# Decoder layer on one core: the attention weights as the stationary operand of the mixing matmuls, and a new order of every engine's step

## The chip, the cores and the metric

The kernel runs on one core of a Trainium2 chip. The metric is the device time of one execution in microseconds. Its five engines are named as in the profile: PE is the matmul engine (PEld its weight loads), DVE the vector engine, ACT the scalar engine, POOL the general one, and SP the queue that issues most DMAs.

## The reference, cut to what matters

One pre-norm decoder layer over x of shape (128 batches, 64 tokens, 128 features), all in float32: causal self-attention with rotation and a distance decay, cross-attention on a context of the same shape, and a gated feed-forward. Both attentions have 16 heads of 8 features.

```python
attn = jax.nn.softmax(scores, axis=-1)                 # per batch and head: 64 x 64
out = jnp.einsum('bhqk,bhkd->bhqd', attn, v)           # 64 x 8 per head
out = jnp.transpose(out, (0, 2, 1, 3)).reshape(b, n, d)
return out @ Wo.T                                      # 128 x 128 projection
```

The change bears on these lines: the sum that the softmax divides by, the product with v, and what stands between it and the projection.

## The kernel before, in words

Two batches are one pair of 128 tokens, and there are 64 pairs. Each engine has its own program, a loop over 72 steps. In step t an engine calls its stage functions in an order written out by hand, each for the pair `at(lag)`, which is pair t - lag; a stage whose pair does not exist is left out. Semaphores tie the engines together. So the order of calls in each `step` function is the order in which that engine's queue runs, and nothing passes anything else on the same engine.

The path of one pair through an attention (A is self, B is cross; `s` is either) is as follows.

- PE turns the normalized input (`turn_self`, `turn_cross`), ACT copies it from PSUM, PE multiplies it by the weights (`self_qkv`, `cross_qkv`), and DVE rotates it (`rotate`) or adds a bias (`add_qk_bias`).
- ACT and POOL split queries and keys in two float16 parts in slots (`self_high`, `cross_high`, `split_low`, `cross_low`), ACT copies the values (`take_values`, L501 to L511), and PE turns the slots (`turn_slots`). ACT copies them (`take_stacked`), and SP spreads the keys into `key_diag` by four DMAs (`spread_keys`).
- PE makes scores with queries as rows (`scores`, in 32x64 tiles of the array, and `self_mask`), DVE takes the largest of each row (`maximum`), POOL splits it, PE turns it (`turn_max`), ACT copies it (`take_shift`). PE makes the scores again with keys as rows (`scoresT_first`, `scoresT_rest`) and adds the shift, and ACT takes the exponent (`exponent`) into `probs`: 128 partitions are two heads x 64 keys, and the columns are 8 head pairs x 2 batches x 64 queries.
- `sum_weights` (L936) multiplies `probs` by a constant of ones: 8 matmuls, 32 stationary columns (the ones), 128 moving columns. `mix` (L947) multiplies it by the values: 16 matmuls, 32 stationary columns (the values, padded with zeros) and 64 moving columns. Both use four column tiles of the array, and the result is already turned: features are rows, tokens are columns. All of this is float32, and one float32 matmul leaves two records, each with a weight load of its own.
- DVE takes the reciprocal of the 128x128 sums (`invert`, L746) and multiplies (`scale_mixed`, L751) into `mixedT`, and PE projects it (`project`, L960) into bank 1 of the scores. DVE adds that to x (`add_residual`, L757).

`scores(s, p)` waits for the `add_residual` of the pair ahead of it, because the projection stands where the new scores are written:

```python
pe.wait_ge(s.stacked_ready, index(p, 1))
if p.first >= 1:
    pe.wait_ge(s.x_updated, index(p))          # L879, L880
```

In the order before, PE calls `project(B)`, `turn_cross`, `scoresT_rest(A)` and then `scores(B)` (L1005 to L1008).

The feed-forward is `turn_ffn`, `gate_up` and `down` on PE, with `ffn_tanh` and `hidden_high` on ACT, `ffn_gated`, `ffn_hidden` and `ffn_residual` on DVE and `hidden_low` on POOL. A row of the profile at L808 is any matmul (the helper `mm`); which it is is told by its operands.

Of the kernel before, what the change touches and what calls it, by code (L numbers as in the profile page):

```python
# [19 lines left out]
TOK = 2 * SEQ  # L20
# [27 lines left out]
def constants():  # L48
# [10 lines left out]
    ones = np.zeros((2, SEQ, 2, 4, DH), np.float32)  # L59
    for h2 in range(2):  # L60
        for i in range(2):
            ones[h2, :, i, 2 * i + h2] = 1
    freq = np.float32(np.pi) ** (np.float32(1) - np.arange(0, DH, 2, dtype=np.float32) / np.float32(DH))
    def packed(dt, *parts):
# [9 lines left out]
        "c_float": packed(F32, k[:, None] * freq[None, :], k[:, None], ones.reshape(128, 2 * 4 * DH)),  # L74
# [8 lines left out]
def build(nc, a, out):  # L83
# [4 lines left out]
    with ExitStack() as ctx:  # L88
# [9 lines left out]
        c_float = sb("c_float", [128, DH // 2 + 1 + 2 * 4 * DH])  # L98
        angle, kpos = c_float[:, 0:DH // 2], c_float[:, DH // 2:DH // 2 + 1]
        ones = c_float[:, DH // 2 + 1:].rearrange("p (i m) -> p i m", i=2)  # L100
# [75 lines left out]
        def attention_state(n, bank, score_bank):  # L176
# [9 lines left out]
            s.values = sb(f"{n}_values", [128, 2, 8, 4, 2 * DH])  # L186
# [4 lines left out]
            s.inv_sum = sb(f"{n}_inv_sum", [128, TOK])  # L191
# [21 lines left out]
            s.sums_ready = sem(f"{n}_sums_ready")  # L213
            s.inv_sum_ready = sem(f"{n}_inv_sum_ready")
            s.mixedT_ready = sem(f"{n}_mixedT_ready")
# [69 lines left out]

        def slot_block(s, u, a):
            return s.slots[:, u, a * BLOCK:a * BLOCK + HEADS * SLOT]
# [14 lines left out]
        def _(sp):  # L302
# [42 lines left out]
            def step(at):  # L345

                spread_keys(B, at(3))
                store(at(7))
                load_context(at(0))
                spread_keys(A, at(0))  # L350

# [5 lines left out]
        def _(pool):  # L357
# [4 lines left out]
            pool.wait_ge(self_values_cleared, 1)  # L362
            pool.memset(A.key_diag[:].bitcast(F32), 0.0).then_inc(self_cleared, 1)
            pool.memset(B.shift[:], 0.0)
            pool.memset(B.values[:], 0.0).then_inc(cross_slots_cleared, 1)
            pool.wait_ge(cross_slots_cleared, 1)
# [81 lines left out]
            def step(at):  # L448

                split_low(at(1))  # L450
                inverse_deviation(at(0))
                split_max(A, at(2))
                normalize_cross(at(3))
                split_self(at(0))
                normalize_ffn(at(6))
                split_ffn(at(6))
                split_max(B, at(4))
                hidden_low(at(7))
                add_out_bias(at(4))
                cross_low(at(3))  # L460
                add_rotation(at(0))

            run(step, {4: lambda: pool.wait_ge(out_bias_ready, 1)})
# [3 lines left out]
        def _(act):  # L467
# [32 lines left out]
            @for_live_pairs  # L500
            def take_values(s, p):  # L501


                if p.first >= 2:
                    act.wait_ge(s.mixed_ready, index(p, -1))
                v = s.lin[:, 2 * D:3 * D].rearrange("p (j i t d) -> p j i t d", i=2, t=2, d=DH)
                for b in range(2):
                    for t in range(2):
                        last = act.activation(s.values[SEQ * t:SEQ * (t + 1), p.u, 4 * b:4 * b + 4, 0:4:3, t * DH:(t + 1) * DH],  # L509
                                              v[SEQ * b:SEQ * (b + 1), :, :, t, :], ACT.Copy, scale=1 / W_SCALE if s.causal else 1.0)  # L510
                last.then_inc(s.values_ready, 1)  # L511
# [34 lines left out]
            @for_live_pairs  # L546
            def take_stacked(s, p):
# [22 lines left out]
            def step(at):  # L570

                self_high(at(1))
                turn_ffn_in(at(7))
                take_stacked(B, at(4))
                self_values(at(1))
                ffn_tanh(at(7))
                take_shift(A, at(2))
                take_stacked(A, at(1))
                turn_cross_in(at(3))
                exponent(A, at(2))  # L580
                turn_self_in(at(0))
                hidden_high(at(7))
                take_shift(B, at(4))
                cross_high(at(3))
                cross_values(at(3))
                exponent(B, at(4))

# [4 lines left out]
        def _(dve):  # L592
# [188 lines left out]
            def step(at):  # L781

                all_moments_after_first(at(0))
                maximum(A, at(2))
                invert(B, at(5))
                scale_mixed(B, at(5))
                normalize_self(at(0))
                ffn_gated(at(7))
                add_residual(B, at(5))
                ffn_hidden(at(7))  # L790
                maximum(B, at(4))
                add_qk_bias(at(3))
                invert(A, at(2))
                scale_mixed(A, at(2))
                rotate(at(0))
                add_residual(A, at(2))
                ffn_residual(at(7))

            run(step, {1: spread_value_bias, 2: add_up_out_bias, 3: late_setup})
# [3 lines left out]
        def _(pe):  # L803
# [132 lines left out]
            def sum_weights(s, p):  # L936


                pe.wait_ge(s.probs_ready, index(p, 1))
                for i in range(2):  # L940
                    for j in range(4):
                        hp = 2 * j + i
                        last = mm(s.scores[32 * j:32 * j + 32, 1, 0:TOK], ones[:, i, :], s.probs[:, hp * TOK:(hp + 1) * TOK], i == 0)
                last.then_inc(s.sums_ready, 1)

            @for_live_pairs
            def mix(s, p):  # L947

                pe.wait_ge(s.probs_ready, index(p, 1))
                for i in range(2):  # L950
                    for b in range(2):
                        for j in range(4):
                            hp = 2 * j + i
                            v = s.values[:, p.u, 4 * b + j, 2 * i:2 * i + 2, :].rearrange("p c d -> p (c d)")
                            last = mm(s.scores[32 * j:32 * j + 32, 0, SEQ * b:SEQ * (b + 1)], v,
                                      s.probs[:, hp * TOK + b * SEQ:hp * TOK + (b + 1) * SEQ], i == 0 and b == 0)
                last.then_inc(s.mixed_ready, 1)

# [35 lines left out]
            def step(at):  # L994

                scores(A, at(2))
                turn_ffn(at(7))
                self_mask(at(2))
                sum_weights(B, at(5))
                gate_up(at(7))  # L1000
                mix(B, at(5))
                scoresT_first(A, at(2))
                turn_max(A, at(2))
                turn_slots(A, at(1))
                project(B, w_cross_out, at(5))  # L1005
                turn_cross(at(3))
                scoresT_rest(A, at(2))
                scores(B, at(4))  # L1008
                turn_self(at(0))
                cross_qkv(at(3))  # L1010
                sum_weights(A, at(2))
                mix(A, at(2))
                turn_max(B, at(4))
                scoresT_first(B, at(4))
                self_qkv(at(0))
                scoresT_rest(B, at(4))
                project(A, w_self_out, at(2))
                down(at(7))
                turn_slots(B, at(3))
# [37 lines left out]
```

## Time and profile before

| what | value |
|---|---|
| runs of the kernel | 712.72, 713.37, 721.03 us; median 713.37 |
| the profiled execution, its own time | 712.84 us |
| its span, first to last instruction | 711.1 us |
| busy: PE, PEld, DVE, ACT, POOL | 659.0, 547.4, 576.8, 564.9, 512.4 us |
| mean granted clock of TensorE, as a share of full speed | 0.978 |
| instructions on PE | 18370 matmuls, as many weight loads |

The profiled execution stands 0.5 us under the median, and its span leaves 1.7 us of its own time outside. In the timeline, a row merges instructions of one line and shape; its first number is the start in us, its second how long it lasts in all, and rows of PE overlap because matmuls are pipelined. From the start of one row to the start of the next is what the group costs the engine.

### The profile page before, as it was taken

The numbers are of one execution on the slowest core, as the hardware profiler recorded it, in microseconds if no ns is written. First come the engines' busy times: TensorE is split into PE (matmuls) and PEld (weight loads), VectorE is DVE, ScalarE is ACT, GpSimd is POOL, SyncE is SP. The second block draws the span as 40 slices with busy tenths as digits, with TensorE's granted clock in tenths as the row PEclk, the third lists the DMA queues.
The fourth block names the chain that finished last, engine by engine and source line by source line (L and its number), as shares of the span: only waits on it lengthen the run. The fifth ranks groups of instructions, "written<-read, shape, count | busy, mean of one in ns | idle before, by whom it ended". The sixth has DMA issues, their size and how long they took to land.

```text
span 711.1 us, 43576 instructions
## 1 busy us (share of the span) xinstructions
PE 659.0 (93%) x18370; PEld 547.4 (77%) x18370; DVE 576.8 (81%) x1464; ACT 564.9 (79%) x1351; POOL 512.4 (72%) x983
## 2 busy tenths in 40 slices
PE   1678999999999999999999999999999999999863
PEld 0467888887888888888788888888888888888752
DVE  6447888888888888888888888888888888888742
ACT  4358888888888888988898889888888888888641
POOL 5346778777777777777777777778777777777642
PEclk9999999999999999999999999999999999999965
DMA  5433122222222222222222222222222222222100
GB/s 157 117 86 83 34 47 47 44 39 43 48 38 44 43 49 42 37 44 48 42 39 44 48 41 42 42 48 45 45 36 46 48 42 38 42 47 46 30 17 12
DMA packets 167762, 34.33 MB, mean 48 GB/s; under 512 B 142096, under 2 KB 167056, under 8 KB 167568
## 3 DMA queue, kind: packets, MB, share of 16 engines
q1 hardware_dynamic: 167136, 31.34, 22.3%
q8 instruction: 146, 2.39, 1.5%
q14 instruction: 48, 0.39, 0.2%
q10 hardware_dynamic: 432, 0.21, 0.1%
HBM read 10.53 MB, written 4.19 MB: 21 GB/s over the span
## 4 chain that ended last, share of the span: by engine, by line
PE 78%; ACT 5%; DMA 4%; SPq 4%; issue 3%; DVE 2%; POOL 2%; POOLq 0%; DVEq 0%; ACTq 0%
PE psum L808 66%; PE psum L862 7%; PE psum L814 3%; SPq L332 3%; DMA self_key_diag<-self_stacked 2%; DMA cross_key_diag<-cross_stacked 1%; ACT cross_probs L544 1%; ACT cross_values L509 1%; PE psum L830 1%; DMA w_int<-in_w_int 1%; PE psum L831 1%; ACT cross_stacked L552 1%; ACT cross_slots L497 1%; ACT self_slots L497 1%; POOL rstd L375 1%
## 5 line engine op out<-in xcount | busy, mean ns | idle before, releaser
L743 DVE TENSOR_REDUCE cross_max_wide<-psum 128x16 f32<-128x1024 f32 x64 | 78.4, 1225 | 36.3 <-PE psum L808 36.3
L397 POOL TENSOR_TENSOR self_slots<-rot,self_slots 128x256 f16<-128x256 f32 x64 | 43.2, 675 | 52.0 <-ACT self_slots L497 52.0
L743 DVE TENSOR_REDUCE self_max_wide<-psum 128x16 f32<-128x1024 f32 x64 | 78.2, 1222 | 2.5 <-PE psum L808 0.7
L552 ACT ACTIVATE self_stacked<-psum 128x1024 f16<-128x1024 f16 x64 | 65.5, 1023 | 17.0 <-PE psum L862 17.0
L544 ACT ACTIVATE cross_probs<-psum 128x1024 f32<-128x1024 f32 x64 | 65.5, 1024 | 5.0 <-PE psum L808 3.4
L544 ACT ACTIVATE self_probs<-psum 128x1024 f32<-128x1024 f32 x64 | 65.5, 1024 | 1.6 <-PE psum L808 1.4
L446 POOL TENSOR_TENSOR ffn_hidden<-ffn_hidden 128x384 f16<-128x384 f32 x64 | 58.5, 914 | 10.1 <-ACT ffn_hidden L568 10.1
L375 POOL TENSOR_TENSOR rstd<-var_eps,minus_half 128x3 f32<-128x3 f32 x70 | 61.6, 880 | 5.5
L552 ACT ACTIVATE cross_stacked<-psum 128x1024 f16<-128x1024 f16 x64 | 65.2, 1018 | 0.0
L748 DVE RECIPROCAL self_inv_sum<-psum 128x128 f32<-128x128 f32 x64 | 61.3, 957 | 4.7 <-PE psum L808 4.7
L385 POOL TENSOR_TENSOR rot<-rot_a,rot_b 128x256 f32<-128x256 f32 x64 | 46.5, 727 | 24.3 <-DVE rot_b L726 17.6
L748 DVE RECIPROCAL cross_inv_sum<-psum 128x128 f32<-128x128 f32 x64 | 60.7, 948 | 2.0 <-PE psum L808 2.0
L808 PE MATMUL psum<-self_stacked,self_key_diag 128*128 128x64 f16 x1024 | 52.9, 196 | 8.0 <-DVE self_max_wide L743 6.1
L539 ACT ACTIVATE cross_shift<-psum 64x64 bf16<-64x64 f32 x64 | 13.9, 217 | 55.0 <-PE psum L808 55.0
L509 ACT ACTIVATE self_values<-psum 64x64 f32<-64x64 f32 x256 | 55.4, 216 | 2.2
L808 PE MATMUL psum<-ffn_inputT,w_in 128*128 128x128 f16 x768 | 55.9, 224 | 1.0 <-ACT ffn_inputT L491 1.0
L808 PE MATMUL psum<-w_both,cross_inputsT 128*128 128x128 f32 (+1 forms) x256 | 56.7, 344 | 0.0
L509 ACT ACTIVATE cross_values<-psum 64x64 f32<-64x64 f32 x256 | 54.9, 214 | 2.2
L808 PEld LDWEIGHTS psum<-self_stacked,self_key_diag 128*128 128x128 f16 x1024 | 43.4, 99 | 16.6 <-DVE self_max_wide L743 7.5
L808 PEld LDWEIGHTS psum<-ffn_inputT,w_in 128*128 128x128 f16 x768 | 44.6, 100 | 14.0 <-issue 12.3
L808 PE MATMUL psum<-cross_stacked,cross_key_diag 128*128 128x64 f16 x1024 | 51.5, 194 | 1.8 <-DMA cross_key_diag<-cross_stacked 1.2
L441 POOL TENSOR_TENSOR cross_slots<-cross_qk,cross_slots 128x256 f16<-128x256 f32 x64 | 43.0, 672 | 14.1 <-ACT cross_slots L497 9.3
(131 smaller groups left out, 2017.9 us busy)
## 6 DMA issues: line engine op xcount, KB each, us to landing
self_key_diag<-self_stacked SPq DMA_DIRECT2D x256, 32.0 KB, 2.3
cross_key_diag<-cross_stacked SPq DMA_DIRECT2D x256, 32.0 KB, 2.0
context<-in_ctx SPq DMA_DIRECT2D x64, 64.0 KB, 2.9
out_x<-x_all SPq DMA_DIRECT2D x64, 64.0 KB, 3.0
x_all<-in_x SPq DMA_DIRECT2D x3, 896.0 KB, 5.5
x_all<-in_x SPq DMA_DIRECT2D x1, 832.0 KB, 5.0
w_int<-in_w_int SPq DMA_DIRECT2D x1, 576.0 KB, 6.4
w_both<-in_w_both SPq DMA_DIRECT2D x2, 256.0 KB, 4.3
```

The lines of the kernel that those rows point to most:

```text
L375: pool.tensor_tensor(rstd[:, t.u], var_eps[:], minus_half[:].broadcast_to([128, 3]), ALU.pow).then_inc(rstd_ready, 1)
L385: pool.tensor_tensor(rot[:].rearrange("p a h d -> p (a h d)"), rot_a[:].rearrange("p a b -> p (a b)"), rot_b[:].rearrange("p a b -> p (a b ...
L397: pool.tensor_tensor(low_slots(A, p.u)[:, :, :, 0:DH], rot[:], high_slots(A, p.u)[:, :, :, 0:DH], ALU.subtract).then_inc(A.low_ready, 1)
L441: pool.tensor_tensor(low_slots(B, p.u)[:, :, :, 0:DH], cross_qk[:], high_slots(B, p.u)[:, :, :, 0:DH], ALU.subtract).then_inc(B.low_ready, 1)
L446: pool.tensor_tensor(F.hidden16[:, 1], F.hidden[:], F.hidden16[:, 0], ALU.subtract).then_inc(F.hidden_low, 1)
L509: last = act.activation(s.values[SEQ * t:SEQ * (t + 1), p.u, 4 * b:4 * b + 4, 0:4:3, t * DH:(t + 1) * DH], v[SEQ * b:SEQ * (b + 1), :, :, ...
L544: act.activation(s.probs[:].rearrange("p (b n) -> p b n", b=2), s.scores, ACT.Exp, scale=SCORE_SCALE).then_inc(s.probs_ready, 1)
L552: act.activation(s.stacked[:, p.u].rearrange("p a n -> p (a n)"), s.lin.bitcast(F16), ACT.Copy).then_inc(s.stacked_ready, 1)
L743: dve.tensor_reduce(s.neg_max, s.scores.rearrange("p b (h k) -> p (b h) k", k=SEQ), AX.X, ALU.max, negate=True).then_inc(s.max_ready, 1)
L748: dve.reciprocal(s.inv_sum[:], s.scores[:, 1, 0:TOK]).then_inc(s.inv_sum_ready, 1)
L808: return pe.matmul(o, lhsT, rhs, start=start, stop=True, skip_group_check=True)
L862: last = pe.transpose(turned[:, at:at + TOK], slot_block(s, p.u, a)[:, g * TOK:(g + 1) * TOK], ident16[:])
```

## The change

- `sum_weights` and the constant of ones are gone. The values have a ninth column for each head, a one, in blocks of two heads for each batch: `values` is [128, 2, 8 head pairs, 2 batches, 2 heads, 9], zero where key partition and head do not match.
- `mix` takes 64 columns of `probs` (one batch, one head pair) as the stationary operand and 18 columns of values as the moving one: 16 float32 matmuls in two column tiles of 64. The result has tokens as rows, and each head's sum beside its 8 features.
- `invert` takes the reciprocal of 128x16 sums instead of 128x128. `scale_mixed` multiplies by it, spread over each head, into a new tile `mixed`. PE turns that (`turn_mixed`, one float32 transpose), ACT copies it (`take_mixed`, 128x128) to `mixedT`, and `project` is as before.
- The steps of all five programs have another order, with other lags. On PE `self_qkv`, `project(A)`, `scoresT_rest(B)`, `turn_slots(B)` and `down` are called one step later and in its first third; `project(B)`, `turn_cross`, `scores(B)` now follow each other directly.
- POOL has four small memsets more at the start (the ones), and the two setup calls of DVE come a step later.

```diff
 def take_values(s, p):
-                v = s.lin[:, 2 * D:3 * D].rearrange("p (j i t d) -> p j i t d", i=2, t=2, d=DH)
+                v = s.lin[:, 2 * D:3 * D].rearrange("p (n t d) -> p n t d", t=2, d=DH)
...
+                        last = act.activation(s.values[SEQ * t:SEQ * (t + 1), p.u, :, b, t, 0:DH], v[SEQ * b:SEQ * (b + 1), :, t, :], ACT.Copy, scale=1 / W_SCALE if s.causal else 1.0)
+            def take_mixed(s, p):
+                act.wait_ge(s.mixed_turned, index(p, 1))
+                act.activation(s.mixedT[:], turned_mixture(s), ACT.Copy).then_inc(s.mixedT_ready, 1)
 def invert(s, p):
-                dve.wait_ge(s.sums_ready, index(p, 1))
-                dve.reciprocal(s.inv_sum[:], s.scores[:, 1, 0:TOK]).then_inc(s.inv_sum_ready, 1)
+                dve.wait_ge(s.mixed_ready, index(p, 1))
+                dve.reciprocal(s.inv_sum[:], mixed_and_sums(s)[:, :, DH]).then_inc(s.inv_sum_ready, 1)
 def scale_mixed(s, p):
-                dve.wait_ge(s.mixed_ready, index(p, 1))
                 dve.wait_ge(s.inv_sum_ready, index(p, 1))
-                dve.tensor_tensor(s.mixedT[:], s.scores[:, 0, 0:TOK], s.inv_sum[:], ALU.mult).then_inc(s.mixedT_ready, 1)
+                dve.tensor_tensor(s.mixed[:].rearrange("p (h d) -> p h d", d=DH), mixed_and_sums(s)[:, :, 0:DH],
+                                  s.inv_sum[:].unsqueeze(2).broadcast_to([128, HEADS, DH]), ALU.mult).then_inc(s.mixed_scaled, 1)
-            def sum_weights(s, p):
...
 def mix(s, p):
+                for hp in range(HPAIRS):
                     for b in range(2):
+                        at = hp * TOK + b * SEQ
+                        last = mm(s.scores[SEQ * b:SEQ * (b + 1), 0, hp * 2 * (DH + 1):(hp + 1) * 2 * (DH + 1)], s.probs[:, at:at + SEQ],
+                                  s.values[:, p.u, hp, b].rearrange("p t c -> p (t c)"), hp == 0)
+            def turn_mixed(s, p):
+                pe.wait_ge(s.mixed_scaled, index(p, 1))
+                pe.transpose(turned_mixture(s), s.mixed[:], ident[:]).then_inc(s.mixed_turned, 1)
```

The order of the steps after the change, lag in brackets:

```
SP    spread_keys A(0), load_context(1), store(6), spread_keys B(2)
POOL  cross_low(4), add_out_bias(5), inverse_deviation(0), add_rotation(1), split_max A(2), normalize_ffn(6),
      normalize_cross(3), split_low(1), split_self(0), split_ffn(6), split_max B(4), hidden_low(7)
ACT   take_mixed A(2), turn_self_in(0), cross_high(3), cross_values(3), exponent B(4), turn_ffn_in(6),
      take_stacked B(3), self_high(0), take_shift A(1), ffn_tanh(6), take_mixed B(4), self_values(0),
      exponent A(1), turn_cross_in(2), hidden_high(6), take_stacked A(0), take_shift B(3)
DVE   invert B(6), normalize_self(1), scale_mixed B(6), ffn_gated(8), add_residual B(6), ffn_hidden(8),
      maximum B(5), invert A(3), scale_mixed A(3), add_qk_bias(4), ffn_residual(8), add_residual A(3),
      all_moments_after_first(0), rotate(1), maximum A(2)
PE    down(8), project A(3), scoresT_rest B(5), self_qkv(1), scores A(2), turn_ffn(7), self_mask(2),
      turn_slots B(4), mix B(5), gate_up(7), turn_max A(2), scoresT_first A(2), turn_mixed B(5),
      scoresT_rest A(2), project B(5), turn_cross(3), scores B(4), turn_slots A(1), mix A(2),
      cross_qkv(3), turn_max B(4), turn_mixed A(2), turn_self(0), scoresT_first B(4)
```

## Rows read from the trace of the kernel before

**Rows 1.** The page: span, busy time of PE, chain that ended last by engine

```profile
span 711.1 us, 43576 instructions
...
PE 659.0 (93%) x18370; PEld 547.4 (77%) x18370; DVE 576.8 (81%) x1464; ACT 564.9 (79%) x1351; POOL 512.4 (72%) x983
...
PE 78%; ACT 5%; DMA 4%; SPq 4%; issue 3%; DVE 2%; POOL 2%; POOLq 0%; DVEq 0%; ACTq 0%
```

**Rows 2.** Timeline of PE over one step, 370 to 381 us: start, length, group

```profile
370.24 0.65 PE L808 MATMUL psum<-cross_probs,cross_values 128*32 128x64 f32 x32
370.82 0.41 PE L808 MATMUL psum<-self_stacked,self_key_diag 128*128 128x64 f16 x8
371.06 0.22 PE L808 MATMUL psum<-c_bfloat,self_max_wide 128*128 128x64 bf16 x2
...
371.57 0.46 PE L808 MATMUL psum<-w_both,cross_mixedT 128*128 128x128 f32 x2
371.87 0.27 PE L830 MATMUL psum<-ident,cross_normed 128*128 128x128 f32 x1
...
372.09 0.40 PE L808 MATMUL psum<-self_stacked,self_key_diag 128*128 128x64 f16 x8
...
373.26 0.28 PE L814 MATMUL psum<-ident,self_split 128*128 128x128 f16 x2
373.38 0.87 PE L808 MATMUL psum<-w_both,cross_inputsT 128*128 128x128 f32 x4
374.18 0.65 PE L808 MATMUL psum<-self_probs,c_float 128*32 128x128 f32 x16
374.65 0.63 PE L808 MATMUL psum<-self_probs,self_values 128*32 128x64 f32 x32
375.21 0.23 PE L808 MATMUL psum<-c_bfloat,cross_max_wide 128*128 128x64 bf16 x2
...
378.25 0.28 PE L814 MATMUL psum<-ident,ffn_split 128*128 128x128 f16 x2
378.47 0.41 PE L808 MATMUL psum<-c_bfloat 32*64 32x256 bf16 x8
378.81 0.65 PE L808 MATMUL psum<-cross_probs,c_float 128*32 128x128 f32 x16
379.39 0.84 PE L808 MATMUL psum<-ffn_inputT,w_in 128*128 128x128 f16 x12
380.16 0.65 PE L808 MATMUL psum<-cross_probs,cross_values 128*32 128x64 f32 x32
```

**Rows 3.** Groups of PE's weight loads by form: busy us, mean ns

```profile
L808 PEld LDWEIGHTS psum<-w_both,cross_inputsT 128*128 128x128 f32 x256 | 34.2, 194 | 0.1
L808 PEld LDWEIGHTS psum<-cross_probs,cross_values 128*32 128x32 f32 x2048 | 32.3, 110 | 7.7 <-issue 1.4
```

**Rows 4.** Chain that ended last, in the tail: `project(B)`, its residual, then `scores(B)`

```profile
672.14 0.50 PE psum L808 x2
...
672.67 0.30 DVE x_all L761
672.97 0.14 issue
673.11 0.48 PE psum L808 x32
```

**Rows 5.** Timeline of ACT in the same step

```profile
369.83 0.90 ACT L509 ACTIVATE self_values<-psum 64x64 f32<-64x64 f32 x4
370.76 0.49 ACT L560 ACTIVATE ffn_tanh<-psum 128x384 f32<-128x384 f32 x1
371.32 0.22 ACT L539 ACTIVATE self_shift<-psum 64x64 bf16<-64x64 f32 x1
...
372.99 1.02 ACT L544 ACTIVATE self_probs<-psum 128x1024 f32<-128x1024 f32 x1
```

**Rows 6.** Chain that ended last, in the ramp: a reciprocal ahead of the rotation

```profile
41.85 0.97 DVE self_inv_sum L748
```

More of the change, by code:

```diff
@@ L73, in constants @@
     return {
[L74 removed]
+        "c_float": packed(F32, k[:, None] * freq[None, :], k[:, None]),
         "c_eye": np.eye(128, dtype=np.float32),
@@ L458, in step @@
                 hidden_low(at(7))
[L459 to L463, printed above, removed]
+            run(step, {5: lambda: pool.wait_ge(out_bias_ready, 1)})
         @block.scalar
@@ L570, in step @@
             def step(at):
[L572 to L580, printed above, removed]
+                take_mixed(A, at(2))
                 turn_self_in(at(0))
-                hidden_high(at(7))
-                take_shift(B, at(4))
                 cross_high(at(3))
@@ L586, in step @@
                 exponent(B, at(4))
+                turn_ffn_in(at(6))
+                take_stacked(B, at(3))
+                self_high(at(0))
+                take_shift(A, at(1))
+                ffn_tanh(at(6))
+                take_mixed(B, at(4))
+                self_values(at(0))
+                exponent(A, at(1))
+                turn_cross_in(at(2))
+                hidden_high(at(6))
+                take_stacked(A, at(0))
+                take_shift(B, at(3))
             run(step, {3: lambda: act.wait_ge(cross_slots_cleared, 2)})
@@ L781, in step @@
             def step(at):
+                invert(B, at(6))
+                normalize_self(at(1))
+                scale_mixed(B, at(6))
+                ffn_gated(at(8))
+                add_residual(B, at(6))
+                ffn_hidden(at(8))
+                maximum(B, at(5))
+                invert(A, at(3))
+                scale_mixed(A, at(3))
+                add_qk_bias(at(4))
+                ffn_residual(at(8))
+                add_residual(A, at(3))
                 all_moments_after_first(at(0))
+                rotate(at(1))
                 maximum(A, at(2))
[L785 to L799, printed above, removed]
+            run(step, {2: spread_value_bias, 3: add_up_out_bias, 4: late_setup})
         @block.tensor
@@ L994, in step @@
             def step(at):
+                down(at(8))
+                project(A, w_self_out, at(3))
+                scoresT_rest(B, at(5))
+                self_qkv(at(1))
                 scores(A, at(2))
@@ L998, in step @@
                 self_mask(at(2))
-                sum_weights(B, at(5))
+                turn_slots(B, at(4))
+                mix(B, at(5))
                 gate_up(at(7))
-                mix(B, at(5))
+                turn_max(A, at(2))
                 scoresT_first(A, at(2))
-                turn_max(A, at(2))
-                turn_slots(A, at(1))
+                turn_mixed(B, at(5))
+                scoresT_rest(A, at(2))
                 project(B, w_cross_out, at(5))
                 turn_cross(at(3))
-                scoresT_rest(A, at(2))
                 scores(B, at(4))
+                turn_slots(A, at(1))
+                mix(A, at(2))
+                cross_qkv(at(3))
+                turn_max(B, at(4))
+                turn_mixed(A, at(2))
                 turn_self(at(0))
[L1010 to L1013, printed above, removed]
                 scoresT_first(B, at(4))
[L1015 to L1019, printed above, removed]
             run(step, {2: project_value_bias, 3: cross_waits, 7: ffn_waits})
```

65 lines of the change are left out of this document (31 added, 34 removed).

## The prediction

> **What bounds the kernel now.** I read the page first: PE is busy for 659.0 of 711.1 us, more than any other engine, and 78% of the chain that ended last is PE's [rows 1]. A share does not say that PE is the limit in every part of the step, so the next view is PE's timeline over one step. The same group, `mix(B)`, starts at 370.24 and again at 380.16, so a step lasts 9.92 us, and in this window each row of PE starts before the one above it has ended: PE never waits [rows 2]. What a step costs is therefore the sum of what its PE groups cost from start to start, and a microsecond taken from DVE or ACT is worth nothing there. Of 711.1 us, 64 such steps make 635; the rest is the start, the ramp of the first pairs, the drain, and scattered short waits.
>
> So two questions decide. What does PE's work sum up to after the change, and does the new order still have every input ready when PE gets to it?
>
> **PE's work, part by part.**
>
> Removed, the sums. `sum_weights(A)` costs 374.65 - 374.18 = 0.47 us, `sum_weights(B)` 379.39 - 378.81 = 0.58 [rows 2]. Together -1.05 us a step. The longer one holds a change of the array's tiling: the same two transposes cost 0.12 before a group of whole-array matmuls (373.26 to 373.38) and 0.22 before one in tiles (378.25 to 378.47), so a switch costs some 0.10 [rows 2]. The step has eleven switches before and ten after; the one saved is inside the 0.58.
>
> Rebuilt, the mix. Before it costs 0.58 (B, 370.24 to 370.82) and 0.56 (A, 374.65 to 375.21), each with the switch out of tiles. Its 32 records run in rounds of four tiles, eight rounds, (0.56 - 0.10)/8 = 0.057 us a round. The sums took 0.47/4 = 0.12 a round with twice the columns: both are bound by the moving columns, some 0.055 for 64. After the change a round moves 18 columns, some 0.016. But its weight load has 64 columns instead of 32. From the two float32 loads, (194 - 110)/(128 - 32) = 0.875 ns a column [rows 3]: 32 columns cost 0.028, hidden under 0.055 before, and 64 cost 0.056, hidden under nothing after. There are 16 matmuls of two records in two tiles, so each tile makes 16 loads, one after the other: 16 x 0.056 = 0.90, and with the switch 1.0 us. Lower bound: the loads would be hidden or faster, and the moving columns alone bind, 16 x 0.016 + 0.10 = 0.35. Upper bound: the two tiles' loads do not overlap, 32 x 0.056 + 0.10 = 1.9. I take 1.0, as four tiles' loads evidently overlap before: eight rounds of four loads of 0.028 would need 0.90 if one went after the other, and the whole group takes 0.56 [rows 2, 3]. Two mixes: 2.0 - 1.14 = +0.86.
>
> The skill speaks against this form. The Trainium skill, TensorEngine Tiling (Array Packing), section Performance Considerations, advises to swap the operands and use column tiling when the moving operand has few columns, with four tiles at 32 and two at 64. With 18 moving columns the old form, values stationary, is the one it asks for. By that factor of two alone a mix would cost 2 x 0.57 = 1.14 instead of 1.0, and the sum below would rise by 0.28 a step, 18 us.
>
> Added, `turn_mixed`. One float32 transpose costs (372.09 - 371.87)/2 = 0.11 [rows 2]. Both new ones come behind or among short float16 matmuls that hide little of their load, so I take 0.14 (0.11 to 0.20): +0.28 for two. `cross_qkv` now starts on an array just drained, with a 128-column load in the open, +0.03 at most.
>
> PE's sum: -1.05 + 0.86 + 0.28 + 0.03 = +0.12. The change takes as much from PE as it gives: 9.92 becomes 10.04. With the mix's ends and the transposes' it is 8.7 to 12.
>
> **The other engines.** DVE loses most: a reciprocal of 128 columns takes 0.97 in its place in the ramp [rows 6]; one of 16 columns takes between 0.12 (in proportion) and 0.97, and I take 0.2. ACT gains two copies of 128 columns: between the 0.22 of 64 columns and the 0.49 of 384 [rows 5], 0.27 each. ACT was busy for 564.9/64 = 8.8 a step at most, now 9.3; POOL is unchanged. None passes PE's 10.0. The four memsets and the smaller constant are on no path that I can price: 0 to 0.5 us once.
>
> **Does the order still feed PE?** Here the new order moves things closer. I follow three places where PE waits for a round trip.
>
> First, `project(B)`, `turn_cross`, `scores(B)`. The scores wait for the residual of the projection just made (L880). From the start of `project(B)` PE's own work is 0.30 for the projection (371.57 to 371.87) and 0.22 + 0.10 for `turn_cross` with its switch: 0.62 [rows 2]. The round trip is measured in the drain, where the two stand as close: from 672.14, projection 0.50, DVE 0.30, and PE starts `scores(B)` at 673.11, 0.97 in all; with the projection's first load hidden, 0.46 instead of 0.50, it is 0.93 [rows 2, 4]. PE waits 0.93 - 0.62 = 0.31. Before, `scoresT_rest(A)`, from 372.09 on, stood between and covered it. Behind the wait stand `turn_slots(A)`, `mix(A)` and all the rest of the step, and they are late by as much. Bounds: 0 if `scores(B)` were late anyway, 0.5 if DVE still sits in `ffn_gated`.
>
> Second, `turn_max(A)`, `scoresT_first(A)`, `turn_mixed(B)`, `scoresT_rest(A)`. PE's own work is 0.06 + 0.24 + 0.14 = 0.44; the round trip over `take_shift` is 0.23 for the two matmuls (as `turn_max(B)` at 375.21), ACT 0.22 and some 0.05 to pass it on: 0.50 [rows 2, 5]. PE waits 0.06. Before, `turn_slots(A)`, `project(B)` and `turn_cross` stood between.
>
> Third, `turn_max(A)` to `mix(A)` over ACT's queue: `take_shift`, `ffn_tanh`, `take_mixed(B)`, `self_values`, `exponent(A)`. That is 0.23 + 0.12 + 0.39 + 0.17 + 0.90 + 1.07 = 2.9 us, each copy some 0.10 less than its row, since the next starts before it ends [rows 5]. PE's own work between is 2.7 us. It would wait 0.2, but the two waits above lie in the same stretch and already make it 0.37 later. So this adds nothing now; it would bind if the first wait were absent, and then costs 0.2.
>
> Elsewhere I find slack: `invert(B)`, `scale_mixed(B)` reach `turn_mixed(B)` about when PE does, with `gate_up` (0.77, 379.39 to 380.16) as the cover; without it 0.7 us would be open.
>
> Waits: 0.31 + 0.06 = 0.37 (0.2 to 0.6). The step comes to 10.04 + 0.37 = 10.41, +0.49. The step length holds for about 60 of the steps; the ramp and drain have their own chains.
>
> **Ramp and drain.** In the ramp PE has little work, and the loop over `rotate`, the slots and the next pair's input sets the pace. There `invert(A)` with its 0.97 stood ahead of `rotate` [rows 6], and now is 0.2 and elsewhere: four steps by 0.8 to 1.2, say -4 us (0 to -10). The pipeline is shorter by 0.2 of a step (`self_qkv` to `down`), -2. A few of the scattered waits now fall into waits that are there anyway, -1.
>
> **Sum.** Against the profiled execution's own 712.84: + 60 x 0.49 = +29.4, -4 -2 -1 = -7, which makes 735.2. The median of the runs is 0.5 above it: 735.7. I say 736.
>
> **Rivals.**
>
> (a) The order feeds PE after all. `scores(B)` or its residual come otherwise than I paired them, and only PE's sum counts: 60 x 0.12 = +7, less 7 for the ramp, 713. For it: before, nothing in a step made PE wait [rows 2], and DVE is much freer. Against it: rows 4 show the round trip at 0.97 with nothing else in the way. The price of the cover is 18 to 22 us. Chance 0.30.
>
> (b) The weight loads do not bind, and the change does on PE what it is built for. Each mix costs 0.35: the step falls by 1.3, to 9.1 with the waits; ACT's 9.3 is then the bound, the step is 9.3 to 9.5, and the time is 713 - 60 x 0.5 - 7 = 676. It decides from the point where a 64-column load costs under some 0.03. For it: nothing in the trace before shows a load of 64 float32 columns. Against it: the two measured loads lie on one line by columns [rows 3]. This is the rival on the other side. Chance 0.05.
>
> (c) The loads of the two tiles go one after the other: 1.9 a mix, +1.8 a step more, 736 + 60 x 1.8 = 844. Against it stand the four overlapping tiles of rows 2. The Trainium skill, TensorE: Matmul & The Clock Gate, Part 3 (What overlaps and what doesn't), says that a weight load overlaps matmuls in flight only when the row group differs, and here all tiles share their rows. By that rule this rival would hold; the rows contradict it for tiles of 32 columns. Chance 0.03.
>
> (d) A further queue becomes the bound. `take_stacked(A)` to `scoresT_first(A)`, over four DMAs of SP, now has under 6 us, and ACT's third chain adds its 0.2: the step is 10.7, 60 x 0.78 - 7 = +40, 753. Chance 0.12.
>
> **How the numbers follow.** The forecast has 0.50, the rivals 0.30, 0.05, 0.03, 0.12. About 2% is what a measurement of this kernel can tell from no change; that is 699 to 728. The forecast's own range is 722 to 752 (step +0.25 to +0.75), of which some 0.06 of chance lies under 728; rival (a) is almost all within 2%, with 0.04 over. So faster 0.05, same 0.32, slower 0.63. The range must reach rival (a) for the most part and (d) wholly: 708 to 760. It leaves out (b), (c) and the lower tail of (a).
>
> **What would show it.** In the profile after: `mix` records with 64 stationary columns, two close together and then 0.056 to the next two, 1.0 us in all; weight loads some 28 ns longer than the 110 of 32 columns; `scores(B)` waiting on DVE's residual L761 in every step, by 0.3; a step of 10.4; DVE's reciprocal at 0.2. The prediction is wrong if PE's timeline has no wait ahead of `scores(B)`, or if `mix` starts to its follower in 0.5 or in 1.9.

## The result, and the profile after

| | before | after |
|---|---|---|
| runs, median | 716.02 us (4 runs, 712.72 to 721.03) | 741.67 us (4 runs, 739.27 to 744.34) |
| ratio | | 1.0339, 95% interval 1.0291 to 1.0387: slower |
| profiled execution, its span | 712.84, 711.1 | 739.27, 737.4 |

The forecast was 736, range 708 to 760. The page of the kernel after, busy times and the chain that ended last, against [rows 1]:

```profile
span 737.4 us, 39741 instructions
...
PE 677.3 (92%) x16450; PEld 571.7 (78%) x16450; DVE 497.1 (67%) x1464; ACT 582.7 (79%) x1479; POOL 509.5 (69%) x987
...
PE 87%; DVE 5%; issue 3%; ACT 2%; POOL 1%; DMA 1%; SPq 0%; POOLq 0%; DVEq 0%; ACTq 0%
```

DVE's 80 us less did not shorten the kernel. PE has 1920 matmuls fewer and is busy 18 us longer: fewer instructions is not less work. One step of PE's timeline after, against [rows 2], from `mix(B)` to `mix(B)`:

```profile
369.89 1.11 PE L823 MATMUL psum<-cross_values,cross_probs 128*64 128x18 f32 x32
370.94 0.84 PE L823 MATMUL psum<-ffn_inputT,w_in 128*128 128x128 f16 x12
...
371.91 0.31 PE L964 MATMUL psum<-ident,cross_mixed 128*128 128x128 f32 x1
372.15 0.41 PE L823 MATMUL psum<-self_stacked,self_key_diag 128*128 128x64 f16 x8
...
372.86 0.47 PE L823 MATMUL psum<-w_both,cross_mixedT 128*128 128x128 f32 x2
373.16 0.27 PE L845 MATMUL psum<-ident,cross_normed 128*128 128x128 f32 x1
373.27 0.27 PE L846 MATMUL psum<-ident,context 128*128 128x128 f32 x1
373.80 0.44 PE L823 MATMUL psum<-cross_stacked 32*64 32x64 f16 x32 [0.26 <-DVE x_all L776]
374.18 0.62 PE L877 MATMUL psum<-ident,self_slots 128*128 128x128 f16 x8
374.73 1.11 PE L823 MATMUL psum<-self_values,self_probs 128*64 128x18 f32 x32
375.77 0.92 PE L823 MATMUL psum<-w_both,cross_inputsT 128*128 128x128 f32 x4
376.53 0.22 PE L823 MATMUL psum<-c_bfloat,cross_max_wide 128*128 128x64 bf16 x2
376.59 0.31 PE L964 MATMUL psum<-ident,self_mixed 128*128 128x128 f32 x1
376.74 0.28 PE L829 MATMUL psum<-ident,self_split 128*128 128x128 f16 x2
...
380.46 1.11 PE L823 MATMUL psum<-cross_values,cross_probs 128*64 128x18 f32 x32
```

The next `mix(B)` starts at 380.46: the step is 10.57 us, against 9.92. Read from start to start, a mix costs 1.05 and 1.04, `turn_mixed` 0.24 (B) and 0.15 (A), and `scores(B)` starts 0.64 behind the start of `turn_cross` at 373.16, where `turn_cross` alone needs 0.31 (0.22 + 0.10 for the change of tiling [rows 2]): PE waits 0.33. The bracket, 0.26, is what the profile shows idle, and names the releaser. The view of waits says how often (16.4 us in 63 waits), and the view by form gives the new instructions' durations:

```profile
PE psum L823 <- DVE x_all L776: 16.4, 63, 0.5
```

```profile
L823 PEld LDWEIGHTS psum<-self_values,self_probs 128*64 128x64 f32 x2048 | 65.9, 139 | 7.2 <-ACT self_probs L552 0.7 <-issue 0.2
...
L557 ACT ACTIVATE self_mixedT<-psum 128x128 f32<-128x128 f32 x64 | 17.7, 277 | 3.6 <-PE psum L964 3.5
...
L763 DVE RECIPROCAL self_inv_sum<-psum 128x16 f32<-128x16 f32 x64 | 16.5, 257 | 31.3 <-PE psum L823 31.3
```

A regular step is not the mean step. The ninth and the 64th `self_qkv` start as follows, first before, then after:

```profile
92.69 0.65 PE L808 MATMUL psum<-w_self,self_inputsT 128*128 128x384 f16 x3
...
647.26 0.65 PE L808 MATMUL psum<-w_self,self_inputsT 128*128 128x384 f16 x3
```

```profile
93.24 0.65 PE L823 MATMUL psum<-w_self,self_inputsT 128*128 128x384 f16 x3
...
674.23 0.65 PE L823 MATMUL psum<-w_self,self_inputsT 128*128 128x384 f16 x3
```

55 steps take 554.57 us before and 580.99 after: 10.08 and 10.56 each. After, mean and regular step agree. Before, the mean is 0.16 above the regular 9.92; 16 of the 55 steps are over 0.1 longer than it. So the step grew by 0.65 where it is regular and by 0.48 on average, and these 55 steps make 26.4 us, where the whole span grew by 26.3. The ramp lost 0.6 and the drain gained 0.7.

### The profile page after: what moved, and what is told of

It is laid out like the page before. It is cut to its first block, busy times and chain, and to the rows that moved or that the text cites. A ratio compares the mean times of both kernels' runs of the same rounds, so it can differ in the third digit from the quotient of the medians.

```text
span 737.4 us, 39741 instructions
## 1 busy us (share of the span) xinstructions
PE 677.3 (92%) x16450; PEld 571.7 (78%) x16450; DVE 497.1 (67%) x1464; ACT 582.7 (79%) x1479; POOL 509.5 (69%) x987
## 4 chain that ended last, share of the span: by engine, by line
PE 87%; DVE 5%; issue 3%; ACT 2%; POOL 1%; DMA 1%; SPq 0%; POOLq 0%; DVEq 0%; ACTq 0%
PE psum L823 73%; PE psum L877 9%; PE psum L829 3%; DVE x_all L776 3%; PE psum L964 2%; POOL ffn_hidden L455 1%; DMA x_all<-in_x 1%; DMA self_key_diag<-self_stacked 1%; DVE cross_max_wide L758 1%; ACT cross_probs L552 0%; DVE self_max_wide L758 0%; ACT self_stacked L565 0%; SPq L335 0%; POOL rstd L384 0%; ACT ffn_tanh L573 0%
## 5 line engine op out<-in xcount | busy, mean ns | idle before, releaser
L823 PE MATMUL psum<-cross_values,cross_probs 128*64 128x18 f32 x2048 | 71.3, 212 | 2.0 <-ACT cross_probs L552 2.0
L781 DVE SCALAR_TENSOR_TENSOR ffn_gated<-ffn_tanh,psum 128x384 f32<-128x384 f32 x64 | 35.5, 554 | 55.3 <-ACT ffn_tanh L573 55.3
L823 PE MATMUL psum<-self_values,self_probs 128*64 128x18 f32 x2048 | 72.3, 214 | 0.3 <-ACT self_probs L552 0.3
L823 PEld LDWEIGHTS psum<-cross_values,cross_probs 128*64 128x64 f32 x2048 | 64.9, 138 | 9.0 <-ACT cross_probs L552 2.6
L823 PEld LDWEIGHTS psum<-self_values,self_probs 128*64 128x64 f32 x2048 | 65.9, 139 | 7.2 <-ACT self_probs L552 0.7
L823 PE MATMUL psum<-w_both,cross_inputsT 128*128 128x128 f32 (+1 forms) x256 | 59.0, 353 | 0.0
L518 ACT ACTIVATE self_values<-psum 64x64 f32<-64x64 f32 x256 | 57.1, 223 | 2.3
L401 POOL TENSOR_TENSOR cross_max_wide<-cross_max_wide 128x16 bf16<-128x16 f32 x64 | 14.0, 218 | 62.4 <-DVE cross_max_wide L758 62.4
L776 DVE TENSOR_TENSOR x_all<-psum,x_all 128x128 f32<-128x128 f32 x128 | 37.3, 292 | 26.4 <-PE psum L823 26.4
L429 POOL TENSOR_SCALAR ffn_normed<-x_all,moments,rstd 128x128 f32<-128x128 f32 x64 | 51.3, 801 | 0.4
```

The source lines that it names most:

```text
L429: pool.tensor_scalar(normed[2][:], x_of(p), moments[:, t.u, 2, 0:1], rstd[:, t.u, 2:3], ALU.subtract, ALU.mult).then_inc(normed_ready[2], 1)
L518: last = act.activation(s.values[SEQ * t:SEQ * (t + 1), p.u, :, b, t, 0:DH], v[SEQ * b:SEQ * (b + 1), :, t, :], ACT.Copy, scale=1 / W_SCAL ...
L776: dve.tensor_tensor(x_of(p), s.scores[:, 1, 0:D], x_of(p), ALU.add).then_inc(s.x_updated, 1)
L781: dve.scalar_tensor_tensor(F.gated[:], F.tanh[:], 1.0, F.gate[:, 0:HIDDEN], ALU.add, ALU.mult).then_inc(F.gated_ready, 1)
L823: return pe.matmul(o, lhsT, rhs, start=start, stop=True, skip_group_check=True)
```

## The experiments

The theory after the result: PE's sum rose by its mixes, bound by the loads of 64 columns, and `scores(B)` waits 0.33 in each step for the residual because its cover is gone; 60 such waits are 20 us. The rival: the wait is only the last of several suppliers, and another takes its place. In the table, the regular step is the median of the 55 distances between starts of `self_qkv`, the mean step their mean. Times are medians; the kernel before has 716.13, 713.02, 712.69 and 715.36 us in the four groups of runs.

| kernel | us | ratio to before | regular, mean step |
|---|---|---|---|
| before | | | 9.93, 10.08 |
| after | 741.67 | 1.0339 [1.0291, 1.0387] | 10.56, 10.56 |
| r1_cover | 741.00 | 1.0336 [1.0305, 1.0368] | 10.59, 10.60 |
| r2_forms_alone | 776.56 | 1.0828 [1.0790, 1.0866] | 11.06, 11.07 |
| r3_order_alone | 728.53 | 1.0161 [1.0131, 1.0192] | 10.38, 10.43 |
| r4_adjacent | 733.81 | 1.0237 [1.0200, 1.0273] | 10.29, 10.42 |
| r5_fed | 733.87 | 1.0313 [1.0257, 1.0369] | 10.26, 10.46 |
| r6_forms_alone2 | 743.33 | 1.0423 [1.0383, 1.0464] | 10.55, 10.56 |
| r7_wide | 742.98 | 1.0417 [1.0378, 1.0456] | 10.61, 10.64 |
| r8_joined | 712.85 | 0.9994 [0.9970, 1.0018] | 9.92, 10.08 |
| r9_joined2 | 705.01 | 0.9896 [0.9874, 0.9918] | 9.89, 9.94 |
| r10_half | 736.02 | 1.0309 [1.0265, 1.0353] | 10.32, 10.53 |
| r11_moves_only | 748.97 | 1.0445 [1.0373, 1.0516] | 10.56, 10.67 |

**r4_adjacent: the cover taken away in the kernel before.**

```diff
+                scoresT_rest(A, at(2))
                 project(B, w_cross_out, at(5))
                 turn_cross(at(3))
-                scoresT_rest(A, at(2))
                 scores(B, at(4))
```

> The kernel before with one call moved: scoresT_rest(A) ahead of project(B), so that project(B), turn_cross, scores(B) follow each other. Theory: one wait of 0.31 us a step ahead of scores(B), step 10.23, 16 to 20 us over the kernel before. Rival (the wait is swallowed by the scattered waits for instructions and data that the kernel before has): under 10 us more.

It cost 17.7 us, and the regular step rose by 0.36. The same wait appears, in the same size, in a kernel that has nothing else of the change (PE's timeline):

```profile
373.39 0.44 PE L808 MATMUL psum<-cross_stacked 32*64 32x64 f16 x32 [0.25 <-DVE x_all L761]
```

So the price of the adjacency is shown by itself: one line of the order, 0.3 to 0.4 us a step.

**r1_cover: the cover given back in the kernel after.**

```diff
                 turn_cross(at(3))
-                scores(B, at(4))
                 turn_slots(A, at(1))
+                scores(B, at(4))
                 mix(A, at(2))
```

> The changed kernel with turn_slots(A) put between turn_cross and scores(B), so that 0.55 us of PE's work covers the residual's round trip. Theory (the wait for the residual costs the step 0.33 us): it goes, a wait of at most 0.1 for exponent(A) comes ahead of mix(A), and the step falls from 10.57 to 10.25 to 10.35 us, 13 to 19 us less than the changed kernel, 722 to 728 us. Rival (ACT's queue or the key DMAs stand right behind that wait): the step stays at 10.5 or more and the time within 4 us of 741.

The theory missed. The residual's wait is gone from the timeline, and the time is the same:

```profile
372.57 0.27 PE L846 MATMUL psum<-ident,context 128*128 128x128 f32 x1
372.90 0.61 PE L877 MATMUL psum<-ident,self_slots 128*128 128x128 f16 x8
373.44 0.44 PE L823 MATMUL psum<-cross_stacked 32*64 32x64 f16 x32
373.86 1.11 PE L823 MATMUL psum<-self_values,self_probs 128*64 128x18 f32 x32
...
376.00 0.40 PE L823 MATMUL psum<-cross_stacked,cross_key_diag 128*128 128x64 f16 x8
376.40 0.51 PE L823 MATMUL psum<-w_down,ffn_hidden 128*128 128x128 f16 x6
```

Two gaps opened, and neither carries a bracket. `turn_slots(A)` starts 0.33 behind the last transpose, which costs 0.11 [rows 2]; `down` starts 0.40 behind a group that costs 0.23 after. The suppliers' timelines show what came just then:

```profile
371.83 0.93 ACT L518 ACTIVATE self_values<-psum 64x64 f32<-64x64 f32 x4
372.79 1.03 ACT L552 ACTIVATE self_probs<-psum 128x1024 f32<-128x1024 f32 x1
```

```profile
375.25 0.22 POOL L401 TENSOR_TENSOR cross_max_wide<-cross_max_wide 128x16 bf16<-128x16 f32 x1 [1.18 <-DVE cross_max_wide L758]
375.43 0.92 POOL L455 TENSOR_TENSOR ffn_hidden<-ffn_hidden 128x384 f16<-128x384 f32 x1
```

`self_values` ends at 372.76, `exponent(A)` at 373.82 with `mix(A)` at 373.86 right behind it, and `hidden_low` ends at 376.35 with `down` at 376.40. `turn_slots(A)` waits for `self_values` by the code; the profile puts its 0.27 of idle time down to "issue", so that this pairing is the least sure of the three. Three suppliers stood behind the wait that was removed, and none of them was visible while it stood.

**r5_fed and r11_moves_only: the suppliers served earlier, with the cover and without.** r5_fed is r1_cover with two more moves; r11_moves_only has the two moves alone.

```diff
 ACT
+                self_values(at(0))
                 take_stacked(B, at(3))
...
 POOL
+                hidden_low(at(7))
                 split_max(B, at(4))
-                hidden_low(at(7))
```

> r1_cover with two calls moved besides: self_values ahead of take_stacked(B) on ACT, where ACT stands idle for 0.5 us, and hidden_low ahead of split_max(B) on POOL. Theory (in r1_cover the covered residual is replaced by three waits: turn_slots(A) for self_values 0.22, mix(A) behind exponent(A) in the same ACT queue, down for hidden_low behind split_max(B) 0.17): these go, the step falls from 10.59 to 10.15 to 10.25 us and the time to 714 to 722. Rival (PE's own sum with the new forms is higher than added up, or the key DMAs bind): step over 10.4, time over 730.

> r5_fed with scores(B) back directly behind turn_cross: the changed kernel with self_values earlier on ACT and hidden_low earlier on POOL, and the residual's round trip open again. Theory (the wait for the residual costs 0.33 on its own once ACT's and POOL's chains are out of the way, and r1_cover gained nothing only because they stood right behind): the step is r5_fed's undisturbed 10.20 plus 0.33 = 10.5, its scattered waits are mostly swallowed, and the time 734 to 741. Rival (the gain of r5_fed came from the two moves alone, the residual is no bound): step at 10.2 to 10.3 and time as r5_fed or less.

An undisturbed step of r5_fed is 10.2 us, as expected (`turn_mixed(B)` starts at 369.89 and again at 380.12); the median of the steps is 10.26, just above it:

```profile
369.89 0.31 PE L964 MATMUL psum<-ident,cross_mixed 128*128 128x128 f32 x1
...
380.12 0.31 PE L964 MATMUL psum<-ident,cross_mixed 128*128 128x128 f32 x1
```

`turn_slots(A)` now starts 0.11 behind the last transpose (371.36 after 371.25), which bears out that it had waited for `self_values`. By the regular step, the cover alone gave nothing (10.59 for 10.56), the moves alone nothing (10.56), both together 0.30. The time missed all the same: r5_fed came out at 733.87, because 22 of its 55 steps are over 0.1 longer than the regular one, and r11_moves_only at 748.97, above what was expected. A new releaser, the DMA of B's keys, stands in the view of waits of each (r5_fed here, then r11_moves_only, where the residual's wait is back as well):

```profile
PE psum L823 <- DMA cross_key_diag<-cross_stacked: 9.5, 16, 0.9
```

```profile
PE psum L823 <- DVE x_all L776: 16.4, 63, 0.5
...
PE psum L823 <- DMA cross_key_diag<-cross_stacked: 3.4, 11, 0.5
```

In both kernels `self_values` now runs ahead of `take_stacked(B)` on ACT and sends it later, and with it the four DMAs of B's keys. The cost of a move includes the DMAs that hang on it: of 55 x 0.30 = 16.5 us, r5_fed lost 9.5 to them, more than half. In r11_moves_only they explain less: of its 10.1 us of span over the kernel after, 3.8 are in the ramp (its ninth `self_qkv` starts at 97.06, not 93.24), which no run explains.

**r3_order_alone: the new order with the old sums and mixes.**

> The kernel before with sum_weights, the old mix and the large reciprocal, but all five steps in the new order, sum_weights directly ahead of mix. Theory (the order itself makes the waits): PE's work is 9.92 less 0.19 for two switches of tiling saved = 9.73, the residual's wait adds 0.31 and take_shift(A)'s 0.15 to 0.25, step 10.2 to 10.3 us, 16 to 22 us over the kernel before. Rival (the order costs nothing without the forms): step at 9.75, 8 to 12 us under the kernel before.

+12.4 us, under the 16 to 22 expected, though the regular step rose by 0.45 to 10.38, above what was expected: the mean step rose by 0.35 only. The expectation counted two changes of tiling saved. The order has ten, as the kernel after, where the kernel before has eleven: one is saved, and 9.92 - 0.10 + 0.32 for the residual + 0.25 for the shift is 10.39. The residual's wait is there (PE's timeline), and `scoresT_first(A)` with `scoresT_rest(A)` takes 0.72 instead of 0.47, the second wait of the prediction:

```profile
376.29 0.88 PE L808 MATMUL psum<-self_stacked,self_key_diag 128*128 128x64 f16 x16
377.01 0.63 PE L808 MATMUL psum<-self_shift,pick 128*128 128x64 bf16 x16
...
378.42 0.67 PE L808 MATMUL psum<-cross_stacked 32*64 32x64 f16 x32 [0.26 <-DVE x_all L761]
```

**r2_forms_alone and r6_forms_alone2: the new forms in the order before.** The sums are dropped, `turn_mixed(B)` stands ahead of `turn_cross`, `project(B)` behind it, `turn_mixed(A)` behind `self_qkv`. The two differ in one line of ACT:

```diff
-                take_mixed(A, at(2))
                 cross_high(at(3))
+                take_mixed(A, at(2))
```

> The new mix, reciprocal, transpose and copy in the order of before (mix(B) in the place of sum_weights(B), turn_mixed(B) behind turn_slots(A), project(B) behind turn_cross). Theory (PE's sum is all that the forms cost): the sums give 1.05 us back, the two mixes take 0.95 more, the transposes and the drained start of cross_qkv 0.3, so the step is 10.1 to 10.2 us with no wait in it, and the time 720 to 730. Rival (the forms' longer round trip over DVE, PE and ACT makes the waits, whatever the order): step 10.4 or more, 738 or more.

> r2_forms_alone with take_mixed(A) behind cross_high instead of ahead of it on ACT. Theory (of r2's 11.07 us, 0.45 is turn_slots(B) waiting for cross_values, because ACT stood 0.74 idle for the turned mixture): ACT does cross_high meanwhile, the wait shrinks to under 0.1, step 10.5 to 10.65, time 740 to 750. Rival (the wait belongs to DVE's or POOL's chain of cross_low): step over 10.9.

The first missed by some 50 us, and what came, a step of 11.06, is its rival: the forms' longer round trip makes waits in the old order too. ACT's timeline, then PE's: `take_mixed(A)` is at the head of ACT's queue 0.74 us before its input, and everything behind it is late, so that `turn_slots(B)` waits for `cross_values`:

```profile
377.09 0.28 ACT L557 ACTIVATE self_mixedT<-psum 128x128 f32<-128x128 f32 x1 [0.74 <-PE psum L964]
377.26 0.62 ACT L506 ACTIVATE cross_slots<-cross_qk 128x512 f16<-128x512 f32 x1
377.78 0.91 ACT L518 ACTIVATE cross_values<-psum 64x64 f32<-64x64 f32 x4
```

```profile
378.84 0.61 PE L877 MATMUL psum<-ident,cross_slots 128*128 128x128 f16 x8 [0.45 <-ACT cross_values L518]
```

One call further down in the queue, the same copy costs some 30 us less (30 instead of 60 over the kernel before). r6_forms_alone2 came as expected, 743.33: the forms without the new order are as slow as the change. Its step of 10.55 is 0.4 above the 10.1 to 10.2 that was added up for PE. The residual is covered in this order, and other loads of PE come late instead, those of `turn_cross` and of `turn_mixed(A)` (view of waits):

```profile
PEld psum L845 <- POOL cross_normed L422: 13.8, 62, 0.6
PEld psum L964 <- DVE self_mixed L768: 12.5, 62, 0.5
```

What forms (+30) and order (+12) cost alone is not a sum: together they cost 26.

**r7_wide: what binds the mix.** The kernel after, with 24 instead of 9 columns for each head: 48 moving columns, 15 of each 24 zero.

> The changed kernel with 24 instead of 9 columns for each head in the values, the added ones zero: 48 moving columns in the mix instead of 18. Theory (a round of the mix is one 64-column load of 0.056 us, and the moving columns, 0.040 for 48, pass under it): the mix keeps its 1.04 to 1.05 us and the time stays within 4 us of 741. Rival (load and moving columns of one tile add up): 16 rounds by 0.025 more, 0.4 us a mix, step up by 0.4 to 0.8, 765 to 790.

The mix stays at 1.07 from start to start, with 2.7 times the columns:

```profile
371.95 1.14 PE L824 MATMUL psum<-cross_values,cross_probs 128*64 128x48 f32 x32
373.02 0.84 PE L824 MATMUL psum<-ffn_inputT,w_in 128*128 128x128 f16 x12
```

The moving columns are free up to there. That alone would also fit a fixed price for each record. The single records of the traces rule it out: at the start of a group, before anything queues, a tile's second load starts 28 ns behind its first where 32 float32 columns are loaded (`mix(B)` before, and `sum_weights` with twice the moving columns), 55 ns where 64 are (both mixes after, and `mix(B)` of r7_wide), and 108 to 110 ns where 128 are (`cross_qkv`). Inside the mixes the loads then follow each other at 58 ns, with 18 moving columns and with 48: the price goes by the columns loaded, and the loads bind.

**r10_half: the loads made cheap.** r5_fed, with the weights and values of the mix in float16; this changes the rounding of the attention weights and leaves all else.

> r5_fed with the attention weights and the values of the mix in float16 (their rounding changes). Theory (a float32 mix is bound by two 64-column loads of 0.056 us a matmul; float16 has one record a matmul with a load of at most 0.03): the mix takes 0.35 to 0.40 instead of 1.04, PE's sum is 8.9, and the step ends at the next bound, ACT's queue or the chains between the engines, at 9.3 to 9.9 us; time 670 to 710. Rival (small matmuls have a floor of their own and the load was not what bound them): the mix over 0.7, step over 9.9.

The mix fell to 0.36, as expected. The step did not follow, and the time, 736, is far above the 670 to 710 expected:

```profile
370.74 0.42 PE L823 MATMUL psum<-cross_values,cross_probs 128*64 128x18 f16 x16
371.10 0.84 PE L823 MATMUL psum<-ffn_inputT,w_in 128*128 128x128 f16 x12
...
373.03 0.41 PE L823 MATMUL psum<-self_stacked,self_key_diag 128*128 128x64 f16 x8 [0.49 <-ACT self_shift L547]
...
376.98 0.23 PE L823 MATMUL psum<-c_bfloat,cross_max_wide 128*128 128x64 bf16 x2 [0.54 <-POOL cross_max_wide L401]
```

1.4 us were taken from PE in each step, and PE now stands idle for most of it, waiting for `take_shift(A)` and `split_max(B)`. Some 10.3 us (10.32 in the table) is what this order needs through its suppliers, with PE busy for 84% of the span only.

**r8_joined and r9_joined2: the kernel before, one tiling change fewer.** `mix(B)` directly behind `sum_weights(B)`; the second kernel also has `turn_cross` ahead of `project(B)`.

```diff
                 sum_weights(B, at(5))
-                gate_up(at(7))
                 mix(B, at(5))
+                gate_up(at(7))
...
-                project(B, w_cross_out, at(5))
                 turn_cross(at(3))
+                project(B, w_cross_out, at(5))
```

> The kernel before with mix(B) directly behind sum_weights(B), ahead of gate_up. Theory (each change of tiling costs 0.09 to 0.10 and two are saved, and no wait comes in their place): step 9.73, 10 to 13 us under the kernel before. Rival (the group takes its time anyway, or ffn_tanh and take_shift(A) on ACT are late by what gate_up is later): within 4 us of the kernel before.

> r8_joined with turn_cross ahead of project(B). Theory (in r8_joined the 0.19 us saved is lost again at project(B), which waits 0.2 for the chain maximum(A), invert(B), scale_mixed(B) on DVE): turn_cross covers it, the step falls from 9.92 to 9.73 to 9.80 us, 8 to 12 us under the kernel before. Rival (another chain of 9.92 us stands behind, or the scattered waits for instructions and key DMAs grow by what is gained, as they did in r5_fed): within 4 us of the kernel before.

The first gained nothing: `project(B)` now waits for DVE's `scale_mixed(B)`, by 0.2. With `turn_cross` as its cover the time is 705.01, 1.0% under the kernel before. The step missed all the same: the regular one is 9.89, not 9.73 to 9.80, because `turn_cross` in its new place waits for POOL, by some 0.2. Of the 7.7 us gained the regular step makes 2 and fewer scattered waits most of the rest (mean step 9.94 for 10.08). So the saved changes of tiling are not shown as the cause of this gain. The view of waits of r8_joined, then of r9_joined2, where the releaser has changed once more:

```profile
PEld psum L808 <- DVE cross_mixedT L754: 11.8, 47, 0.6
```

```profile
PEld psum L830 <- POOL cross_normed L413: 13.4, 52, 1.1
```

## Why the prediction was right, and where it was not

**The mixes.** Predicted 1.0 each, measured 1.05 and 1.04; the sum of the two rows came out 0.09 larger, +0.95 instead of +0.86. The record of a load was expected 28 ns longer than 110 and is 139 ns. That the loads bind, and by their columns, is shown by r7_wide and by the starts of the single loads. The rule of the Trainium skill, TensorE: Matmul & The Clock Gate, Part 3 (What overlaps and what doesn't), by which a load overlaps matmuls in flight only when the row group differs, does not agree with this trace: both tiles share their rows, yet their loads start 7 ns apart, and the next two 58 ns later, while by the records earlier matmuls of 211 ns are still in flight. So 32 loads of 64 columns fit into 1.05 us, where one after the other would have made it 1.9. With the advice of the Trainium skill, TensorEngine Tiling (Array Packing), section Performance Considerations, to swap the operands where the moving one has few columns, the trace agrees in direction: with few columns moving a mix costs 1.05, and the kernel before, whose form is the swapped one, pays 0.56 to 0.58. (It also pays the sums, which makes 1.03 for A and 1.16 for B.) The prediction's estimate from it, 1.14, misses the measured 1.05 by 0.09, its own 1.0 by 0.05.

**`turn_mixed`.** Predicted 0.14 each; 0.15 for A, and 0.24 for B. The 0.09 more is the second wait, predicted at 0.06: `scoresT_rest(A)` starts at 372.15, and ACT ends `take_shift(A)` at 372.10.

**The wait for the residual.** Predicted 0.31 from the round trip in the drain [rows 4], measured 0.33 in the step shown, with the same releaser in 63 steps, and r4_adjacent shows it alone. The third wait, ACT's chain to `mix(A)`, was said to add nothing while the first stands and 0.2 if it were absent. That is what r1_cover showed: the first wait absent, and others in its place. But the prediction then took rival (a), PE's sum alone, as the case in which that wait falls away, and gave it 0.30. That was the weak step: r1_cover is exactly this case and came out at 741, not 713, and not even r5_fed, with all known waits served, came below 733. The price of (a) had no working for the suppliers behind the first wait.

**The step.** Predicted +0.49, measured +0.65. Of the 0.65, the new forms make 0.26 on PE (mixes +0.95, sums -1.05, `turn_mixed` +0.30, `cross_qkv` +0.06), where +0.12 was predicted, and the two waits 0.42, where 0.37 was; small differences of the other groups take 0.03 off. `cross_qkv` has to be read with care: it costs 0.80 from start to start before and 0.76 after, but the 0.80 holds the change of tiling into `sum_weights(A)`, which after the change stands behind another group. Without it 0.70 became 0.76, +0.06 for the +0.03 predicted. The largest miss of the step is the mixes' 0.09.

**Ramp, drain and scattered waits.** Here two terms were mis-sized, in opposite directions. The ramp was to gain 4 us and lost 0.6, though the reciprocal there fell from 0.97 to 0.26: it was not the pace of the ramp. The drain gained 0.7, not 2. (The forecast counts 60 steps, these rows 55. Five steps' growth, some 3 us, is thus inside this ramp and drain; without it they gained 3 us, where 6 were forecast.) The scattered waits were to give back 1 us and gave 9: 55 x 0.16. Put together over 60 steps, the step was forecast 60 x 0.16 = 9.6 us too small. All the rest came out at 26.4 - 60 x 0.65 = -12.6 us instead of -7, which makes up for 5.6 of it. That 736 stands so near to 741.67 is in part luck.

Why the scattered waits vanished is argued, not shown. In the table, kernels with a regular step of 10.55 and more have almost none (the mean is 0.00 to 0.03 above the regular one), those between 10.26 and 10.38 have 0.05 to 0.21: a longer step leaves every supplier more slack. r11_moves_only, with 10.56 and 0.11, is an exception with later key DMAs; r9_joined2, with 9.89 and 0.05, is another. Nor is there one releaser: of the 9 us in the 55 steps of the kernel before, the view of waits puts 2.4 down to key DMAs and 1.8 to "issue", and the rest has no bracket.

**The rivals.** (b), 676 with free loads, is refuted twice: the loads bind, and with the loads made cheap in r10_half the step stays at 10.3, not 9.3 to 9.5. (c) fell with the mix at 1.05. (d), a further supplier as the bound, did not hold in the change itself, but it is what the repairs of it ran into.

## What to carry to other kernels

Price a swap of stationary and moving operand by the columns loaded as well as by the columns moved: here 18 instead of 64 moving columns saved nothing, since 64 instead of 32 had to be loaded. When two instructions that form a round trip through another engine are moved next to each other, the round trip less the work between them is the price in every step, and it can be read in the drain. Before you price the removal of a wait, find the supplier that is late next, and whether the repair itself pushes a copy, and the DMAs behind it, down a queue; a wait with no bracket shows only as a start that came later than the group ahead of it costs.

## What was not expected of the hardware

The two reciprocals are far from proportion: 128x128 take 0.97 [rows 6], 128x16 take 0.26, not 0.12. In float16 a mix of 16 records with 64 columns loaded and 18 moved costs 0.36, against 1.05 for the 32 records of float32: nearly three times less for half the records. The single loads show why: a tile's second load of 64 columns starts 28 ns behind its first in float16 and 55 ns behind in float32, so that each load costs half and there are half as many.
